# Other PSUM banks for the transposed probabilities in the last stage of a graph network, and a later place for the source scores

## The edit

In the last stage the transposed probabilities go to banks 0 and 1 (`pt_ps`), where the aggregate of the group before was; so the wait for `elu_done` moves from the aggregate to ahead of these transposes, and the transposes of `h` no longer wait for `pt_split`. All four source parts of a group, of which three stood inside `final_scores`, now follow both kinds of transposes. VectorE takes the low part of `h` ahead of the top eight instead of behind. In the units of the first layers GpSimd's multiplication by gamma1 waits for `max_done` instead of `x_split`; in the last layer it stays as it was.

```diff
+        pt_ps = z_ps[:, 0:2, :]
...
-            def gather_bias(l, u, follows=True):
+            def gather_bias(l, u, follows=True, ahead=False):
                 wait_alone(pool, norm1_done, u + 1)
                 if follows:
-                    wait_alone(pool, x_split, u + 2)
+                    wait_alone(pool, x_split if ahead else max_done, u + 2)
...
-                if follows:
+                if follows and ahead:
                     wait_alone(pool, max_done, u + 2)
...
-                gather_bias(last, t + 1, follows)
+                gather_bias(last, t + 1, follows, ahead=True)
...
-                transposed_hi(UNITS + k, t_ps)
+                transposed_hi(UNITS + k, pt_ps)
...
-                    for c in range(b * NB, (b + 1) * NB):
-                        if c < TILES - 1:
-                            source_part(c, c % NB == NB - 1)
 
             def final_scores_end():
-                source_part(TILES - 1, True).then_inc(scores_done, 1)
+                for c in range(TILES):
+                    ins = source_part(c, c % NB == NB - 1)
+                ins.then_inc(scores_done, 1)
...
-                transpose_prob(UNITS + k, (kept_done, k + 1), t_ps, weight)
+                if not (isinstance(k, int) and k == 0):
+                    pe.wait_ge(elu_done, k)
+                transpose_prob(UNITS + k, (kept_done, k + 1), pt_ps, weight)
+                if not (isinstance(k, int) and k + 2 >= GROUPS):
+                    transpose_h((relu_done, GROUPS + k + 3))
                 if more:
                     final_scores_end()
-                if not (isinstance(k, int) and k + 2 >= GROUPS):
-                    pe.wait_ge(pt_split, GRAPHS * (UNITS + k + 1))
-                    transpose_h((relu_done, GROUPS + k + 3))
-                if not (isinstance(k, int) and k == 0):
-                    pe.wait_ge(elu_done, k)
                 aggregate(UNITS + k, agg_ps, wh_hi[p], wh_lo[p])
...
                 final_logits(k)
-                top_eight(k)
                 if more:
                     h_low(u + 1)
+                top_eight(k)
...
-                transposed_low(u, t_ps)
+                transposed_low(u, pt_ps)
```

## The computation

```python
h = jnp.maximum(_layernorm(x, axis=-1), 0.0)
Wh = jnp.einsum('bnf,fo->bno', h, W)
e_src = Wh @ a1
e_dst = Wh @ a2
e = e_src[:, :, None] + e_dst[:, None, :]
e = jnp.where(e > 0, e, ALPHA * e)
e = jnp.where(adj > 0, e, NEG_INF)
attention = jax.nn.softmax(e, axis=2)
kth = jax.lax.top_k(attention, 16)[0][:, :, -1:]
attention = jnp.where(attention < kth, 0.0, attention)
h_prime = jnp.einsum('bij,bjo->bio', attention, Wh)
x = x + jax.nn.elu(h_prime)
```

## Where the time went without the edit

| what | value |
|---|---|
| median of 3 runs | 1696.73 us (1694.78 to 1697.3) |
| the profiled execution: its own time, its span | 1697.23 us, 1695.5 us |
| busy over the span: PE, DVE, ACT, POOL | 1582.0, 1386.6, 1224.7, 885.5 us |
| mean granted clock of TensorE | 0.982 |
| 1500 to 1550 us, three steps of the last stage: PE, DVE, ACT, POOL busy, granted clock | 43.70, 35.77, 37.89, 24.38 of 50 us, 1.00 |
| first matmul of `project` in four steps (chain) | 1478.88, 1495.17, 1510.95, 1527.22 us |
| waits of PE, 1450 to 1650 us | 19.1 us for `pt_lo` (before the transposes of `h`), 7.6 us for `ht_lo` |
| waits of PE, 60 to 1380 us (the layers) | 15.6 us for `ht_lo`, 4.6 us for `pt_lo` |
| one source part of 6 matmuls | from 1502.68 to the next work at 1503.35 us |

### One profiled run, no edit

How to read it: one execution, slowest core, us unless ns; L and a number is a source line. 1 busy time by engine, 2 the same in 40 slices (tenths; PEclk the granted TensorE clock), 3 DMA queues, 4 the chain that set the end, 5 groups by cost and what they waited for, 6 DMA issues and landing times.

```text
span 1695.5 us, 35660 instructions
## 1 busy us (share of the span) xinstructions
PE 1582.0 (93%) x10752; PEld 1459.8 (86%) x10752; DVE 1386.6 (82%) x4027; ACT 1224.7 (72%) x2441; POOL 885.5 (52%) x728
## 2 busy tenths in 40 slices
PE   3799999999999999999999999999999998888884
PEld 3689898888899999999999999989898997788784
DVE  6699999999887878787878788888888865767764
ACT  2787778777776777777777777777777764777774
POOL 2355554555555545454545456666666666354453
PEclk9899999999999999999999999999999999999997
DMA  5311101010101000000000111010101011121211
GB/s 179 107 37 36 57 31 62 31 62 6 45 7 38 6 12 6 12 6 12 6 12 8 55 44 34 22 37 19 37 19 37 19 38 38 63 67 57 74 50 37
DMA packets 54505, 64.75 MB, mean 38 GB/s; under 512 B 2624, under 2 KB 47168, under 8 KB 54336
## 3 DMA queue, kind: packets, MB, share of 16 engines
q1 hardware_dynamic: 54464, 64.25, 11.6%
HBM read 51.66 MB, written 12.58 MB: 38 GB/s over the span
## 4 chain that ended last, share of the span: by engine, by line
PE 68%; DVE 19%; issue 7%; ACT 3%; DVEq 2%; POOL 0%; DMA 0%; POOLq 0%; SPq 0%; ACTq 0%
PE y_ps L818 9%; PE y_ps L820 9%; PE y_ps L819 9%; PE z_ps L818 8%; PE z_ps L819 7%; PE z_ps L820 7%; PE s_ps L818 4%; PE s_ps L820 4%; PE s_ps L819 4%; DVE g_raw L1100 3%; DVE pt_lo L1162 2%; DVE stats L1032 2%; PE z_ps L862 2%; PE s_ps L841 2%; DVE ht_lo L1191 1%
## 5 line engine op out<-in xcount | busy, mean ns | idle before, releaser
L818 PE MATMUL y_ps<-w_hi,gt_hi 128*128 128x256 f32 x1536 | 440.5, 287 | 0.0
L819 PE MATMUL y_ps<-w_lo,gt_hi 128*128 128x256 f32 x1536 | 436.4, 284 | 0.0
L820 PE MATMUL y_ps<-w_hi,gt_lo 128*128 128x256 f32 x1536 | 436.3, 284 | 0.0
L670 ACT ACTIVATE z_ps<-z_ps,b_col 128x512 f32<-128x512 f32 x384 | 254.1, 662 | 159.1 <-PE z_ps L820 144.9
L818 PE MATMUL z_ps<-ht_hi,w_hi 128*128 128x512 f32 x768 | 306.3, 399 | 24.3 <-DVE ht_lo L1191 23.4
L819 PE MATMUL z_ps<-ht_lo,w_hi 128*128 128x512 f32 x768 | 300.6, 391 | 0.0
L820 PE MATMUL z_ps<-ht_hi,w_lo 128*128 128x512 f32 x768 | 299.8, 390 | 0.0
L819 PEld LDWEIGHTS y_ps<-w_lo,gt_hi 128*128 128x128 f32 x1536 | 296.5, 193 | 1.9
L818 PEld LDWEIGHTS y_ps<-w_hi,gt_hi 128*128 128x128 f32 x1536 | 296.4, 193 | 1.9
L820 PEld LDWEIGHTS y_ps<-w_hi,gt_lo 128*128 128x128 f32 x1536 | 296.4, 193 | 0.0
L1197 DVE TENSOR_TENSOR gt_lo<-z_ps,gt_hi 128x512 fp32r<-128x512 f32 x384 | 260.4, 682 | 33.4 <-ACT gt_hi L673 31.0
(11 more groups left out here) (123 smaller groups left out, 3780.3 us busy)
## 6 DMA issues: line engine op xcount, KB each, us to landing
h_bias<-in_adj SPq DMA_DIRECT2D x19, 512.0 KB, 3.5
state<-in_x SPq DMA_DIRECT2D x16, 512.0 KB, 3.6
mask<-mask_store SPq DMA_DIRECT2D x32, 256.0 KB, 2.7
w_raw<-in_x SPq DMA_DIRECT2D x16, 512.0 KB, 3.5
out_x<-state SPq DMA_DIRECT2D x16, 512.0 KB, 2.9
w_raw<-in_adj SPq DMA_DIRECT2D x13, 512.0 KB, 4.5
w_raw<-in_w SPq DMA_DIRECT2D x12, 512.0 KB, 3.9
mask_store<-mask SPq DMA_DIRECT2D x16, 256.0 KB, 4.3
```

Of the source, the lines that this page charges most:

```text
L670: nc.scalar.activation(z_ps[:, f % RING, :], z_ps[:, f % RING, :], ACT.Gelu, bias=b1_col[:, bass.ds(l * FB + f, 1)]).then_inc(g_done, 1)
L818: nc.tensor.matmul(out_ap, l_hi, r_hi, start=(first and n == 0), stop=False)
L819: nc.tensor.matmul(out_ap, l_hi, r_lo, start=False, stop=False)
L820: ins = nc.tensor.matmul(out_ap, l_lo, r_hi, start=False, stop=(last and n == len(pairs) - 1))
```

## Timing with the edit

Change in run time: +1.6%.

The changed kernel takes 1721.53 us (median of 4 runs, 1716.38 to 1727.87), the kernel before 1696.87 us; the ratio is 1.0155, with a 95% interval of 1.0135 to 1.0174. The profiled execution took 1716.38 us, with a span of 1714.3 us against 1695.5 us.

The account below looks back on a forecast made before the run. A loop through ScalarE was to bound the last stage: 18.7 us against 16.0, 2.7 more in about 14 steps, 38 us, less a few for a quicker first step and 0 to 5 in the layers: 1732 us, range 1710 to 1744.

Parts of the forecast that it names:

- The forecast of slower: Whole kernel: 1732 us expected, with chances 0.88 slower, 0.04 within 0.2% and 0.08 faster.
- the sum: Last stage: durations of one loop from edges through ScalarE to the source parts, 18.7 us against 16.0 a step.
- another link: Last stage: transposes of group k wait for elu_parts(k - 1), which ScalarE runs only after exps(k).
- The length of the chain: Last stage: one loop through ScalarE takes 18.7 us against 16.0, so 2.7 us more in each of about 14 steps.
- hand-overs: Last stage: some 0.6 us added to the loop's instruction durations.
- the forecast 4.16: Last stage, ScalarE: elu of 1.53 us twice and about 1.1 for its exponential.
- The layers: Layers: TensorE waits only 15.6 us for `ht_lo`, gamma1's later multiplication has slack; 0 to 5 us given back.
- The strongest other side: Last stage: elu done before TensorE reaches the transposes, step about 14 us, time 1668 us; chance of faster 0.08.
- TensorE's mere work of 14: Last stage: a step is TensorE's work alone, about 14 us, if the elu is through before the transposes.

## Looking back

### Why the prediction was right, and where its sizes were off

**The main cause.** The changed kernel is 24.7 us slower because its last stage runs in a closed chain through ScalarE: in the profiled execution that stage grew by 31.5 us, and the layers gave 12.75 us back. The change put all source scores of the next group behind the transposes of `h`. These need the layer norm of `h` (`final_norm`), which ScalarE runs after the exponentials, the elu and the high part of the projection (`project_hi`). So the elu holds up the next scores, and these the next edges, logits, top eight, exponentials and elu. One round takes 17.82 us by the trace, against 15.93 us for a step before; 1.19 us of it are the low part of `h`, which the change moved ahead of the top eight and which no run moved back by itself. Two runs show the chain, each by shortening it. With the elu ahead of the exponentials on ScalarE, and nothing else exchanged, the changed kernel went from 1721.5 to 1679.8 us and its step to 15.6 us. With three of its four source parts put back ahead of the transposes, it took 1681.2 us and its step 15.79 us, less by what three parts of 0.67 us cost.

**The forecast of slower** rested on this chain, and held: 1732 us were forecast and 1721.5 measured. All instructions of the sum lie on the chain, but the prediction named another link first: that the transposed probabilities, in their new banks, must wait for the elu. That wait is real, 1.2 us in every step, but it is not on the chain: behind those transposes TensorE rests another 1.8 us until `final_norm` is through, and with three source parts put back TensorE loses no time for the elu in the steps from 1450 to 1630 us. The link that closes the chain is the place of the source scores behind the transposes of `h`. That is read from the trace; no run had this place without the wait. With the source parts later but still ahead of the transposes of `h`, with banks, waits and VectorE's order of before and the layers' part, the kernel took 1676.7 us, the least of all, so the new banks were not needed for the gain.

**The length of the chain** was forecast at 18.7 us and measured at 17.82. I had added the durations of its instructions and then 0.6 us for hand-overs, which no row had shown. In the trace the next piece often starts before or right at the end of a row's duration: logits of 1.23 us cost 1.15 from start to start, the elu 3.79 instead of the forecast 4.16. The durations without the 0.6 would have given 18.1.

**Rounds at half clock** were not in the sum. Six of 13 rounds took 19.4 instead of 17.8 us, with a granted clock between 0.51 and 0.59 over 3.4 us in each: 6 x 1.63 = 9.8 us. So the two mistakes nearly cancel, by luck: the average round was 18.56 us. In the profiled execution, the fastest of the four, the last stage grew by 31.5 us: 13 x (17.81 - 15.93) = 24.4 us are the longer chain, 9.8 us the clock, 2.8 us one more long step at the end; the first step was 4.8 us shorter, for a reason that no run separates, and the rest, under 1 us, lies at the ends.

**The layers** were forecast to give back 0 to 5 us, because TensorE waited there only 15.6 us for `ht_lo` in 13 waits, and the slack of GpSimd was all that I looked at. The term was too small: with the later multiplication by gamma1 alone the kernel took 1685.7 us, 9.6 us less than before. All 13 waits lay in the first layer, and there VectorE's mask instruction had been 2.60 us long beside GpSimd's multiplication, and was 0.69 us without it; the 13 waits were gone then. The trace of the kernel before shows the long mask, ending 0.56 us behind a GpSimd instruction; it should have been read as a wait. In the changed kernel the last stage starts 12.75 us earlier, with this part alone 10.2 us; the 2.6 us between are not explained. At 9.6 us instead of 0 to 5, this term makes up a good part of the distance from 1732 to 1721.5 us.

**The strongest other side**, that the elu would be through before TensorE comes to the transposes, did not come true in this kernel, but it is what the elu ahead of the exponentials does: 1679.8 us then, not the 1668 us that I had given for it, since the step is 15.6 us and not TensorE's mere work of 14. TensorE waits there 0.9 us a step for the kept probabilities and 0.7 us for `ht_lo`.

### What to carry to other kernels

When work moves behind another instruction, follow what that instruction awaits, through the whole list of the awaited engine in program order: what that engine does first, and who feeds it, may close a loop of which no single wait looks dangerous. Add such a loop from start to start, not by durations, and look in the trace which of several waits ends last. If a loop runs through an engine that waits elsewhere in the step, as ScalarE did for 3.1 us, move work of that engine into that wait.

### What the runs showed of the hardware

VectorE's mask, an int32 comparison written as bf16 with both sides in SBUF, started 0.48 us into GpSimd's 2.52 us multiplication and ended 0.56 us after it; without that multiplication beside it, it took 0.69 us. With the elu ahead of the exponentials, VectorE's negation of four columns (`neg_inv`, 128x4) had a median of 1.84 us, falling beside GpSimd's additions of 2.4 us, against a median of 0.17 us in the kernel before. A two-source instruction just ahead of it, with one source in PSUM and one in SBUF, did not stretch beside them: both parts of `pt_lo` together took 1.29 us there as elsewhere. The Trainium skill, in "Advanced Engine Details and Errata", section "Mode Summary", says that VectorE's second SBUF port is shared with GpSimd, so that GpSimd instructions and VectorE's two-port ones block each other. The mask's 2.60 against 0.69 us agrees; that the mask ran in a two-port mode is not shown by these traces.

TensorE's granted clock fell to 0.51, its level of 1.2 GHz, in some rounds of the changed kernel and not in others, after nearly the same course: busy 6.04 of 7 us, then 1.09 of 3 us, in the round where it fell, and 5.84 of 6.9 us, then 1.09 of 3 us, in the one where it stayed at 1.00:

```profile
1505.50:1512.40 6.90, 5.84 (x35) 1.00 0.00 0
1512.40:1515.40 3.00, 1.09 (x8) 1.00 0.00 0
```

The four runs of the changed kernel order by it: 1716.38 us at a mean granted clock of 0.978, 1719.56 at 0.976, 1723.49 at 0.973 and 1727.87 at 0.969. That spread of 11.5 us, where the kernel before has 2.5, therefore goes with the clock; which rounds it hits was not settled here. In the profiled executions of all four experiments the mean granted clock was 0.982 to 0.983, against 0.982 in the kernel before.
